# A residual graph-attention layer with layer norm: part of the last normalisations moved to GpSimd

## What was changed

In the units normalised in the drain, 107 to 127, three of six tiles are normalised by GpSimd and three by ScalarE, none by VectorE. In units 128 and 129 each of the three engines takes two, and in the tail ScalarE and GpSimd take one each. GpSimd's instructions stand behind all its gathers; they wait for the block's rstd and the unit's sums, not for a step. Stores and the reuse of rstd wait for GpSimd too.

```diff
@@ -681,12 +682,18 @@
                                            in1=verdict[:, 1:2], op0=ALU.is_equal, op1=ALU.mult).then_inc(verdict_ready, 1)
 
         def v_norms(u):
-            if u == TAIL or NORM[u] < NU:
-                return 0
-            return 4 if u in blocks[-1] else 2
+            return 2 if u in blocks[-1] and u != TAIL else 0
+
+        def p_norms(u):
+            if u == TAIL:
+                return 1
+            return 0 if NORM[u] < NU else 2 if u in blocks[-1] else 3
 
         def normed_by_v(u):
             return len([n for n in range(u + 1) if v_norms(n)])
+
+        def normed_by_p(u):
+            return len([n for n in range(u + 1) if p_norms(n)])
 
         def load_rel(sp, u):
             n = groups(u)
@@ -705,6 +712,7 @@
         def store(sp, u):
             sp.wait_ge(normed, u + 1)
             at_least(sp, normed_v, normed_by_v(u))
+            at_least(sp, normed_p, normed_by_p(u))
             if u == TAIL:
                 sp.dma_start(out[u * UT * P:u * UT * P + P, :], x_tail[:, 0, :]).then_inc(tail_stored, 16)
                 sp.dma_start(out[N - LAST:N, :], x_tail[0:LAST, 1, :]).then_inc(tail_stored, 16)
@@ -762,6 +770,21 @@
                 pool.wait_ge(src_ps, u - GR + 1)
                 for w in range(windows(u)):
                     gather(pool, u, w)
+            for u in range(NU):
+                if p_norms(u):
+                    pool_norm(pool, u)
+
+        def pool_norm(pool, u):
+            j = block_of[u]
+            pool.wait_ge(rstd_ready, j + 1)
+            pool.wait_ge(y_sb, UG * u + groups(u))
+            last = tiles(u) - v_norms(u)
+            for k in range(last - p_norms(u), last):
+                at = UT * (u - blocks[j][0]) + k
+                tile = x_tiles(u, k).rearrange("p k d -> p (k d)")
+                ins = nc.gpsimd.tensor_scalar(tile, tile, rstd[:, j % 3, at:at + 1], shift[:, j % 3, at:at + 1],
+                                              ALU.mult, ALU.add)
+            ins.then_inc(normed_p, 1)
 
         def pe_src(pe, u):
             pe.wait_ge(src_in[u % GR], 16 * UW * (u // GR) + 16 * windows(u))
@@ -1015,6 +1038,7 @@
                 if j >= 3:
                     v.wait_ge(normed, blocks[j - 3][-1] + 1)
                     at_least(v, normed_v, normed_by_v(blocks[j - 3][-1]))
+                    at_least(v, normed_p, normed_by_p(blocks[j - 3][-1]))
                 nc.vector.scalar_tensor_tensor(out=rstd[:, j % 3, 0:t], in0=error[:, 0:t], scalar=1.5, in1=root[:, 0:t],
                                                op0=ALU.add, op1=ALU.mult).then_inc(finish_step, 1)
             if part == 6:
@@ -1038,7 +1062,7 @@
             tile = x_tiles(u, k).rearrange("p k d -> p (k d)")
             ins = nc.scalar.activation(tile, tile, ACT.Identity, scale=rstd[:, j % 3, at:at + 1],
                                        bias=shift[:, j % 3, at:at + 1])
-            if k == tiles(u) - v_norms(u) - 1:
+            if k == tiles(u) - v_norms(u) - p_norms(u) - 1:
                 ins.then_inc(normed, 1)
 
         def dve_norm(v, u, k):
@@ -1074,7 +1098,7 @@
         def fast_scalar(act):
             for t in range(STEPS):
                 u, n = agg_at.get(t), norm_at.get(t)
-                norms = tiles(n) - v_norms(n) if n is not None else 0
+                norms = tiles(n) - v_norms(n) - p_norms(n) if n is not None else 0
                 if t < NU:
                     act_src(act, t)
                 for k in range(0, min(norms, 2)):
```

More of the change, by code:

```diff
@@ L350, in gnn_layer @@
         normed_v = sem("normed_v")
+        normed_p = sem("normed_p")
         def at_least(eng, sem, value):
```

## The program it belongs to

```python
z_node = x @ Wn.T
z_edge = edge_attr @ We.T
z_src, z_dst = z_node[src], z_node[dst]
e = leaky_relu(z_src @ a_src + z_dst @ a_dst + z_edge @ a_e, 0.2)
ex = exp(e - segment_max(e, dst)[dst])
alpha = ex / segment_sum(ex, dst)[dst]
h = segment_sum(alpha[:, None] * z_src, dst)
y = x + h
out = (y - mean(y)) / sqrt(var(y) + 1e-5)       # per row of 128
```

## The kernel as it stood

| what | value |
|---|---|
| time, median of 3 | 820.35 us (818.22 to 821.28) |
| profiled execution | 821.91 us, span 820.1 us |
| busy share of the span | PE 84%, DVE 89%, ACT 70%, POOL 66% |
| chain that ended last | DVE 37%, PE 26%, POOL 15%, issue 9%, ACT 6% |
| last gather on GpSimd | about 732 us |
| ScalarE normalisation, 700 to 820 us | 142 of 483 ns |
| VectorE normalisation, 700 to 820 us | 50 of 332 ns |

### Its profile

The page is one execution under the profiler, slowest core; times in us unless marked ns, Lnnn a source line. Parts: engine busy times, 40 slices in busy tenths (PEclk is TensorE's granted clock), DMA queues, the critical chain, the costliest instruction groups (busy, mean ns, idle before and its releaser), DMA issues.

```text
span 820.1 us, 18768 instructions
## 1 busy us (share of the span) xinstructions
PE 691.0 (84%) x5460; PEld 601.0 (73%) x5460; DVE 726.4 (89%) x3707; ACT 570.6 (70%) x1480; POOL 540.7 (66%) x557
## 2 busy tenths in 40 slices
PE   6954242699998999999999999999999999988992
PEld 5954242588887888788788888888888888777771
DVE  3768293789999799999999999999999999999895
ACT  2212121346888789789889789789789888887677
POOL 3577757777777777777777777777777777750000
PEclk9998566699999899999999999999999999999997
DMA  8786936833788588788789889799788788762336
GB/s 274 229 251 205 254 81 166 232 110 98 197 241 252 165 241 253 208 239 253 221 227 256 225 228 252 220 233 254 217 238 255 209 244 252 212 174 92 97 116 197
DMA packets 246691, 171.54 MB, mean 209 GB/s; under 512 B 16687, under 2 KB 236204, under 8 KB 246556
## 3 DMA queue, kind: packets, MB, share of 16 engines
q1 hardware_dynamic: 228588, 130.66, 55.4%
q0 software_dynamic: 17424, 35.73, 16.9%
q10 hardware_dynamic: 576, 3.93, 1.3%
HBM read 117.88 MB, written 52.79 MB: 208 GB/s over the span
## 4 chain that ended last, share of the span: by engine, by line
DVE 37%; PE 26%; POOL 15%; issue 9%; ACT 6%; DMA 5%; SPq 1%; ACTq 0%; DVEq 0%; POOLq 0%
POOL src_rows L381 13%; PE y_bank L970 11%; DVE select L953 10%; PE y_bank L965 8%; DVE junk L803 7%; DVE bn L984 7%; DVE match L834 4%; ACT x_ring L1039 3%; PE z_bank L785 3%; PE t_bank L770 2%; PE row_bank L850 2%; DMA x_ring<-dst_pad,start 2%; DMA rel_bc<-rel_rows 1%; SPq L375 1%; DVE x_ring L586 1%
## 5 line engine op out<-in xcount | busy, mean ns | idle before, releaser
L381 POOL DMA_INDIRECT src_rows<-in_x,src_cols x522 | 511.6, 980 | 164.7 <-issue 158.5
L970 PEld LDWEIGHTS y_bank<-zs_ring,select 128*128 128x128 f32 x2086 | 275.9, 193 | 69.9 <-issue 1.8
L1039 ACT ACTIVATE x_ring<-x_ring,shift,rstd 128x128 f32<-128x128 f32 x730 | 315.1, 485 | 0.0
L970 PE MATMUL y_bank<-zs_ring,select 128*128 128x128 f32 x2086 | 276.6, 276 | 0.0
L965 PE MATMUL y_bank<-x_ring,ident 128*128 128x384 f32 x520 | 217.6, 500 | 22.5 <-DVE select L953 22.4
L984 DVE BATCH_NORM_STATS2 bn<-x_ring 128x6 f32<-128x128 f32 x780 | 218.3, 283 | 6.4 <-ACT x_ring L977 6.2
L953 DVE TENSOR_SCALAR select<-node_iota,rel_cols,w_cols 128x256 f32<-128x256 f32 x522 | 216.4, 414 | 1.0 <-PE y_bank L970 0.9
L803 DVE CUSTOM_DVE_ANT_0 junk<-x_ring,v_dst_row 128x128 bf16<-128x128 f32 x780 | 214.3, 279 | 2.9 <-issue 1.4
L977 ACT ACTIVATE x_ring<-y_bank 128x384 f32<-128x384 f32 x260 | 126.2, 485 | 103.5 <-PE y_bank L970 102.8
L785 PE MATMUL z_bank<-wn_v,src_t 128*128 128x129 f32 x1044 | 148.8, 289 | 1.1 <-ACT zs_ring L793 1.1
L777 ACT ACTIVATE src_t<-t_bank 128x512 f32<-128x512 f32 x131 | 77.8, 594 | 87.8 <-PE t_bank L770 87.0
(11 more groups left out here) (141 smaller groups left out, 319.7 us busy)
## 6 DMA issues: line engine op xcount, KB each, us to landing
x_ring<-in_x SPq DMA_DIRECT2D x130, 384.0 KB
out<-x_ring SPq DMA_DIRECT2D x130, 384.0 KB, 4.0
rel_bc<-rel_rows SPq DMA_DIRECT2D x130, 128.0 KB
x_ring<-in_edge_attr SPq DMA_DIRECT2D x9, 960.0 KB, 5.0
src_rows<-in_x,src_cols POOLq DMA_INDIRECT x522
x_ring<-in_edge_attr ACTq DMA_DIRECT2D x4, 960.0 KB, 5.9
rows_ring<-window_rows SPq DMA_DIRECT2D x9, 48.4 KB
window_rows<-x_ring SPq DMA_DIRECT2D x2, 195.0 KB, 3.7
```

The source lines that it names most:

```text
L381: pool.indirect_dma_start(out=src_rows[:, u % GR, w, :], out_offset=None, in_=x[:, :], in_offset=bass.IndirectOffsetOnAxis(ap=src_cols[:, ...
L970: last = nc.tensor.matmul(bank[:, m * D:(m + 1) * D], select[:, u % 2, 2 * i + j, (m - j) * P:(m - j + 1) * P], zs_ring[:, u % ZR, 2 * i + ...
L1039: ins = nc.scalar.activation(tile, tile, ACT.Identity, scale=rstd[:, j % 3, at:at + 1], bias=shift[:, j % 3, at:at + 1])
```

## Forecast, written ahead of the run

TensorE was taken to pace the drain, VectorE coming last only at block starts, and ScalarE to end last. Gains of 2.5 and 1.3 us less 1.5 for GpSimd's interference gave 2.3 us: 818.0 us, range 813.5 to 827.0.

## On the chip

New time over old: 0.9958, so close to no change.

| | kernel before | kernel after |
|---|---|---|
| median | 820.06 us (21 runs, 815.9 to 821.72) | 815.95 us (21 runs, 813.72 to 822.76) |
| ratio | | 0.9958, 95% interval 0.9945 to 0.9971 |
| profiled execution | 821.91 us, span 820.1 us | 822.76 us, span 821.0 us |

The change makes the kernel 3.4 us faster by the ratio (0.0042 x 820).

The account below looks back on a forecast made before the run.

Parts of the forecast that it names:

- The term for VectorE: Drain up to the last aggregation: normalisations leave VectorE's queue, about 0.5 us at three block starts, 1 near 750 us; 2.5 at most.
- The term for the end: Behind the last aggregation: ScalarE, ending last, loses some five normalisations, about 2 us; stores let some 1.3 us through.
- The term for GpSimd: Drain: 68 normalisations at 292 ns, 0.9 us of a 3.08 us unit; 1.5 us allowed for interference with VectorE's selects.
- The strongest way to the other side: Drain: each select waits 0.29 us for GpSimd, VectorE's unit 3.7 us passes TensorE's; 828 us, chance one in four.

Follow-up runs that it names:

- the repeated profile: The same changed kernel profiled and timed again beside later runs, against the kernel before: median 817.78 us, ratio 0.9979 (0.9964 to 0.9994).

## Looking back

### Why the prediction came out as it did

**The main cause.** VectorE's normalisations stood in its queue ahead of the selects (the selection matrices) that TensorE was waiting for. With VectorE keeping its two of each unit, and one of ScalarE's given to GpSimd, the stretch from unit 115's copy to the tail's took 53.94 us; with the change 51.50 us, at full clock in both. That is 2.4 us. The kernel before and the first profile of the change, with a fall of the clock in both, differ by as much: 55.62 and 53.16 us. The times say the same: with VectorE alone relieved the ratio was 0.9957, with ScalarE alone relieved 1.0001. In the traces a further 1.35 us (15.41 to 14.06) came behind the last aggregation. Together that is 3.8 us, beside a measured 3.4 us (ratio 0.9958) in the first set of runs and 1.7 us (0.9979) in the second.

**Direction and range: right.** Forecast 818.0 us from 820.35, range 813.5 to 827; measured 815.95. The gain was forecast as 2.3 us; it came out as 3.4 us in one set and 1.7 us in the other, so the nearness of the sum says little.

**The term for VectorE: the mechanism right, the size a little low, one of its places empty.** Forecast was half a microsecond at each of three block starts, where the queue holds normalisations ahead of the next selects, and 1 us in the stretch where VectorE sets the pace, 2.5 us at most. Without any work of GpSimd's the stretch took 51.16 us, 2.8 us less than with VectorE keeping its two; with GpSimd's work 2.44 us was left. It came as 0.58 and 0.56 us at two block starts and 1.27 us around units 115 to 120, where the last softmax chain, the last weights and a block's start share VectorE's queue. The third start (units 128 and 129) gave 0.02 us: TensorE had not been waiting for VectorE there. In the kernel before, its waits at block starts were 1.48 us at unit 122 and 1.43 us at unit 127, and none of that kind came later.

**The term for the end: right in size, wrong in its reason, so the size was luck.** The forecast took ScalarE as the engine that ends last and VectorE's 16 normalisations as done in time, and let the stores cap the gain at 1.3 us; 1.35 was measured. But relieving ScalarE alone gave 0.27 us there, and relieving VectorE alone 0.16. In the kernel before, VectorE's 16 ended over two microseconds before ScalarE's and still counted: they began only behind the last chain for rstd, 3.8 us behind the tail's copy, and unit 124's store waits for the first of them. With ScalarE alone relieved that store was issued 4.15 us behind the tail's copy, with the change at 3.05 us, and in both the kernel ended 11.0 us after it; over most of that time the DMA engines moved 273 to 293 GB/s in the first and 282 to 295 in the second. Two limits lay close together, and only the change as a whole moved both. This is read from one trace each of the two partial kernels; in the times the end's share can't be told from noise.

**The term for GpSimd: mis-sized twice.** First its instruction: a mask of 292 ns was taken as the price of a normalisation. It took 442 ns at the least and 518 in the median, so three a unit are 1.6 us and not 0.9. This had no consequence, since a unit takes 3.08 us. Second the interference: 1.5 us were allowed. In the change 0.34 us was found, all of it in the last softmax chain, as holding GpSimd back until that chain was over took the whole of it away (TensorE's wait there 1.56 us again, the stretch 51.15 us, as with no GpSimd work at all). Beside the kernel before, in which VectorE keeps its normalisations, the same load of GpSimd cost 0.76 us.

**The strongest way to the other side: did not happen.** It had each select wait for a whole GpSimd instruction and came to 828 us, which the range, with its end at 827, left out although it had one chance in four. In the change the 35 selects that overlapped GpSimd took 412 ns in the mean and the 59 others 399: VectorE hardly waited. GpSimd did: its instructions took 35.6 us in all, 5.5 us more than 68 of 442 ns, up to 855 ns for one. With 14.70 and 7.60 us of idle time behind its bursts of 18 it could give way; that is where most of the price went. What TensorE felt were three VectorE instructions in the softmax chain: the scan m_run at 555 ns instead of 411, z_sub at 359 instead of 278, and a select at 500 instead of 384. The Trainium skill, "SBUF — State Buffer", section "Who interferes with whom", says that a VectorE instruction with two SBUF inputs contends with a GpSimd instruction that reads SBUF, and one with a single input outside the 2-port modes does not. The trace agrees for m_run and z_sub, which have two inputs, and for the statistics, which have one and took 279 ns beside GpSimd and 281 without; for the select, with one input too, the mode is not shown. The same section says that whoever starts second is blocked until the first's instruction has ended. The trace does not bear this out everywhere: in the repeated profile a GpSimd instruction that started at 751.50 us took 856 ns, while the scan s_run, with two inputs, started behind it at 751.78 us and kept its length (395 ns, 396 without GpSimd's work). The profile's spans of GpSimd are rough, so how the two share is not shown.

**What stays open.** The change with GpSimd's part left out (those tiles not normalised) was timed at 0.9923, while its drain was only 0.34 us shorter than the change's at equal clock. A fall of TensorE's clock behind the wait at unit 117 cost 1.66 us between two executions of one and the same kernel; how often each kernel takes it can't be told from one trace each, and that may be part of the rest. The time up to unit 115's copy, where the kernels do nearly the same, also differs between traces: 747.0 to 750.5 us, and 753.8 us in the one with the long fall. None of this was shown to be the reason.

### What to carry to other kernels

When an in-order queue holds work that nobody waits for ahead of work that the bounding engine waits for, moving it off is worth about its length at each place where that happens (here 0.58 and 0.56 us for two instructions of 0.25 us), and nothing between (0.01 us): count the places in the chain of waits. An idle engine that is slower at it may take it where it has the room to give way. Where two engines and a DMA queue end close together, relieving one engine may leave the end where it was (here 0.16 and 0.27 us, and 1.35 us for both).

### What the runs showed of the hardware

- GpSimd's 128x128 f32 tensor_scalar with two per-partition operands took 442 ns at the least and 518 in the median, beside 332 ns on VectorE and 483 ns on ScalarE for the same work.
- GpSimd beside VectorE: GpSimd's instructions grew to as much as 855 ns, VectorE's selects from 399 to 412 ns in the mean. Single VectorE instructions grew by up to 0.15 us in the softmax chain.
- TensorE's granted clock does not follow from the wait alone: behind waits of 1.87, 1.89, 1.93 and 2.37 us it fell to its lower level (1.2 of 2.4 GHz) for 3.4 us, behind waits of 1.89 and 2.03 us it did not, nor behind 1.55 and 1.56. The same program had both with its 1.89 us, and the fall cost 1.66 us.
